# Two tiles normalised and transposed among the weight chunks, weights' maxima split up, and a tile loop written out, in the first stage of a graph attention kernel

**Profiler page.** One profiled execution on the slowest core, in us unless ns is written; L12 is line 12 of the kernel. 1 busy time (PEld: TensorE's weight loads), 2 busy tenths in 40 slices (PEclk: granted clock), 3 DMA queues, 4 the chain that ended last, 5 costly groups with the idle time before them and its releaser, 6 DMA issues. The chain is left out here.

```text
span 1379.0 us, 29656 instructions
## 1 busy us (share of the span) xinstructions
PE 1286.6 (93%) x10194; PEld 901.0 (65%) x10194; DVE 1090.4 (79%) x2255; ACT 1005.8 (73%) x2253; POOL 675.7 (49%) x610
## 2 busy tenths in 40 slices
PE   7898887989999969999999999999998699999997
PEld 5776444544445458888888788888887244444553
DVE  6998899889873478888888788888886977777771
ACT  3666987886455568989988799989995566666661
POOL 1000731111227477777777777777773344444441
PEclk9898999999999999999999999999999899999999
DMA  7786486443365579999999999999999477777743
GB/s 257 240 300 203 147 310 207 159 163 126 119 222 177 229 262 390 386 366 378 365 384 363 391 395 381 366 355 350 382 366 359 153 186 190 192 188 188 197 104 53
DMA packets 110549, 363.62 MB, mean 264 GB/s; under 512 B 20204, under 2 KB 20988, under 8 KB 110148
## 3 DMA queue, kind: packets, MB, share of 16 engines
q0 software_dynamic: 66048, 225.15, 46.7%
q1 hardware_dynamic: 40996, 135.71, 28.7%
q10 hardware_dynamic: 3360, 0.91, 0.3%
HBM read 299.78 MB, written 72.85 MB: 270 GB/s over the span
## 5 line engine op out<-in xcount | busy, mean ns | idle before, releaser
L1786 PE MATMUL sum_ps<-xg,wgt 128*128 128x256 f16 x4992 | 560.7, 273 | 15.9 <-DMA xg<-d_xp,tables 7.4
L1757 ACT ACTIVATE wgt<-hot,tables 128x128 f16<-128x128 f16 x1664 | 502.3, 388 | 71.8 <-DVE hot L1701 64.1
L1786 PEld LDWEIGHTS sum_ps<-xg,wgt 128*128 128x128 f16 x4992 | 472.5, 98 | 72.5 <-DMA xg<-d_xp,tables 8.1
L1682 POOL DMA_INDIRECT xg<-d_xp,tables x404 | 415.9, 1030 | 128.3 <-issue 119.4
L1555 PE MATMUL xp_ps<-acc 128*128 128x512 f16 x1152 | 266.1, 382 | 9.0 <-DVE acc L1110 4.7
L1741 DVE TENSOR_TENSOR acc<-sum_ps,acc 128x1024 f32 x220 | 269.0, 1223 | 1.8 <-issue 1.6
L2184 PE MATMUL fmm_ps<-xg,tables 128*128 128x512 f16 x1200 | 263.1, 379 | 1.4 <-DVE tables L2013 1.4
L2184 PEld LDWEIGHTS fmm_ps<-xg,tables 128*128 128x128 f16 x1200 | 117.3, 98 | 137.9 <-issue 1.9
L1555 PEld LDWEIGHTS xp_ps<-acc 128*128 128x128 f16 x1152 | 108.6, 98 | 127.1 <-DVE acc L1145 5.2
L1712 DVE TENSOR_TENSOR wgt<-hot,tables 128x512 f16<-128x512 f16 x416 | 157.8, 419 | 0.0
L1740 DVE TENSOR_TENSOR zsum<-z_ps,zsum 128x8 f32 x220 | 36.3, 165 | 98.1 <-PE z_ps L1796 97.0
(11 more groups left out here) (326 smaller groups left out, 1600.0 us busy)
## 6 DMA issues: line engine op xcount, KB each, us to landing
d_xnT<-acc SPq DMA_DIRECT2D x25, 512.0 KB, 3.6
tables<-d_lo SPq DMA_DIRECT2D x40, 320.0 KB, 4.3
own_row<-d_own SPq DMA_DIRECT2D x25, 512.0 KB, 5.8
wdT<-in_x_dram SPq DMA_DIRECT2D x24, 512.0 KB, 5.1
acc<-d_xnT SPq DMA_DIRECT2D x24, 512.0 KB, 5.5
d_xp<-acc SPq DMA_DIRECT2D x24, 512.0 KB, 2.7
d_own<-acc SPq DMA_DIRECT2D x24, 512.0 KB, 4.2
xr<-in_x_dram SPq DMA_DIRECT2D x24, 512.0 KB, 7.3
```

What stands on the lines that cost most here:

```text
L1682: nc.gpsimd.indirect_dma_start(out=xg[s][u][:, :, :].rearrange("p a n -> p (a n)"), out_offset=None, in_=d_xp, in_offset=bass.IndirectOffs ...
L1757: last = nc.scalar.activation(wgt[k % WB][:, u, h, :], hot[k % TURN][:, u, :], ACT.Copy, scale=col(numT[:, h, :], u, q))
L1786: last = nc.tensor.matmul(sum_ps[s][:, h * C:(h + 1) * C], w[:, u, a * HEADS + h, :], x[u][:, b, h * C:(h + 1) * C], start=(u == 0 and h % ...
```

**Starting point.**

| what | value |
|---|---|
| median of 3 runs | 1380.45 us (1380.03 to 1382.31) |
| profiled execution | 1380.72 us, span 1379.0 us, granted clock 0.98 |
| busy share of the span | PE 93%, DVE 79%, ACT 73%, POOL 49% |
| 0 to 37 us (weights) | PE busy 26.52 us, DVE 25.64, ACT 14.55; DMA share 0.66 |
| 37 to 52 us | PE 13.91, DVE 13.30, ACT 8.59; clock 0.74; DMA 0.68 |
| 52 to 104 us (looped turns) | PE 49.73, DVE 50.48, ACT 35.81; clock 1.00; DMA 0.88, 298 GB/s |
| 104 to 130 us | PE 24.70, DVE 22.36, ACT 15.45; clock 1.00; DMA 0.55 |
| one part of the maxima; `hot_hi`; `hot_lo` | 1.14 us; 6.96 us; 1.29 us (DVE) |
| one tile: normalise, transposes, counts, logits | 1.24 us (ACT), 1.10, 0.58, 1.91 us (PE) |

**Reference program.**

```python
def layernorm(x):                                   # rows of 1024, eps 1e-5, no gain or bias
    return (x - mean(x)) / sqrt(var(x) + 1e-5)

# x (3125, 1024) f32, src and dst (50000,) int32, dst sorted
def gnn(x, src, dst, W, att_src, att_dst, bias):    # 4 heads of 256 columns
    xp = (x @ W).reshape(3125, 4, 256)
    a_src, a_dst = einsum(xp, att_src), einsum(xp, att_dst)      # one logit per node and head
    src, dst = concat(src, range(3125)), concat(dst, range(3125))
    e = leaky_relu(a_src[src] + a_dst[dst], 0.2)
    ee = exp(e - segment_max(e, dst)[dst])
    alpha = ee / segment_sum(ee, dst)[dst]
    return relu(segment_sum(xp[src] * alpha, dst).reshape(3125, 1024) + bias)

x = x + gnn(layernorm(x), ...)
x = x + quantised_linear(layernorm(x), weight, bias)   # blocks of 32 on an fp6 grid, 1024 x 1024
```

**Change tried.** VectorE takes the maxima of weight chunks 0 and 1 before it makes the digits of dst, and the statistics of tile 0 before `hot_hi`. Chunks 2 to 4 come behind turn 0, chunks 5 to 7 and the rest of the maxima behind turn 2, the last reduction behind turn 3. VectorE's loop of turns 0 to 19 is written out, as the last four were. ScalarE takes root and normalised tile of tiles 0 and 1 among the weight chunks, and TensorE turns tile 0 ahead of the last transposes of `wa` and tile 1 behind them; the transpose of the maxima stands behind turn 2 on TensorE, their spreading behind turn 4. The loops of ScalarE and SyncE are as they were.

```diff
@@ VectorE
+            def part(c):
+
+                dve.wait_ge(w_in[c], 16)
+                return nc.vector.tensor_reduce(out=part_max[:, c:c + 1], in_=w[:, c, :], axis=AX.X, op=ALU.max,
+                                               apply_absolute_value=True)
+
+            part(0)
+            part(1)
             dve.wait_ge(dst_in, 16 * 3)
...
+            stat(0, 0, 0)
             hots(hot_hi[:, :, :], dhi[:, :, :], HPAD, 32).then_inc(hi_ready, 1)
 
-            stat(0, 0, 0)
-
-            for c in range(KC):
-                dve.wait_ge(w_in[c], 16)
-                last = nc.vector.tensor_reduce(out=part_max[:, c:c + 1], in_=w[:, c, :], axis=AX.X, op=ALU.max,
-                                               apply_absolute_value=True)
...
+            def largest_of_all():
+
+                dve.wait_ge(bias8_in, 16)
+                nc.vector.tensor_reduce(out=bias_most[:, :], in_=bias8[:, :], axis=AX.X, op=ALU.max, apply_absolute_value=True)
+                for c in range(5, KC):
+                    last = part(c)
+                own.link(last)
...
+                dve.wait_ge(wa_kept, 1)
+                nc.vector.tensor_reduce(out=largest[:, 2:3], in_=wa[:, :, 0:HEADS].rearrange("p c v -> p c v"), axis=AX.XY, op=ALU.max,
+                                        apply_absolute_value=True).then_inc(largest_ready, 1)
+
+            def most_of_all():
+
+                dve.wait_ge(most_turned, 1)
+                own.link(nc.vector.tensor_reduce(out=most[:, :], in_=small_ps[0:3, 2 * P:3 * P], axis=AX.X, op=ALU.max))
+                nc.vector.tensor_scalar(most_row[:, :], ident[0:3, 0:3], most[:, :], None, ALU.mult).then_inc(most_row_ready, 1)
...
-            with dve.Fori(0, TURNS - 1) as i:
-                back = own.enter(i, XS * (STAT_LINKS + ROOT_LINKS))
-                for j in range(XS):
-                    turn(i, j)
-            own.leave(back, TURNS - 1)
-            for j in range(XS):
-                turn(TURNS - 1, j, last=True)
+            for t in range(TILES - 1):
+                turn(t // XS, t % XS, last=(t // XS == TURNS - 1))
+                if t == 0:
+                    for c in range(2, 5):
+                        part(c)
+                if t == 2:
+                    largest_of_all()
+                if t == 3:
+                    most_of_all()
@@ ScalarE
-                if c == KC // 2:
+                if c == 3:
                     root(0, 0)
+                if c == 5:
+                    root(1, 1)
+                    norm(0, 0)
+                if c == 7:
+                    root(2, 0)
+                    norm(1, 1)
             keep_wa(KC - 1)
+            tile(0, 0, None)
             act.wait_ge(wa_turned, 1)
...
-            for t in range(XS):
-                turn(t, t, 16 if t == 3 else None, first=t)
+            for t in range(2, XS):
+                turn(t, t, 16 if t == 3 else None)
@@ TensorE
+            tile(0, 0)
+            pe.wait_ge(waT_kept, KC)
+            for c in range(KC):
+                last = nc.tensor.transpose(small_ps[:, c * 2 * HEADS:(c + 1) * 2 * HEADS], waT[:, c * P:(c + 1) * P],
+                                           ident[0:2 * HEADS, 0:2 * HEADS])
+            last.then_inc(wa_turned, 1)
+            pe.wait_ge(hi_ready, 1)
+            tile(1, 1)
+            counts(0, 0, True, False)
             pe.wait_ge(wa_kept, 1)
-            pe.wait_ge(largest_ready, 1)
-            nc.tensor.transpose(small_ps[0:3, 2 * P:3 * P], largest[:, :], ident[:, :]).then_inc(most_turned, 1)
-            tile(0, 0)
-            pe.wait_ge(most_row_ready, 1)
-            nc.tensor.matmul(small_ps[:, 3 * P:3 * P + 3], ones[0:3, :], most_row[:, :], start=True, stop=True).then_inc(most_spread, 1)
-            pe.wait_ge(hi_ready, 1)
-            turn(0, 0, start=True)
+            logit(0, 0)
             turn(1, 1)
             for t in range(2, TILES - 1):
                 pe.wait_ge(lg_kept, t - 1)
                 turn(t, t % 2, stop=(t == HBATCH - 1))
+                if t == 2:
+                    pe.wait_ge(largest_ready, 1)
+                    nc.tensor.transpose(small_ps[0:3, 2 * P:3 * P], largest[:, :], ident[:, :]).then_inc(most_turned, 1)
+                if t == 4:
+                    pe.wait_ge(most_row_ready, 1)
+                    nc.tensor.matmul(small_ps[:, 3 * P:3 * P + 3], ones[0:3, :], most_row[:, :], start=True, stop=True).then_inc(most_spread, 1)
```

More of the change, by code:

```diff
@@ L511, in _ @@
[L511 to L522, removed]
+            def largest_of_all():
[4 more added lines that the diff above has]
+                own.link(last)
+                own.link(nc.vector.tensor_reduce(out=largest[:, 0:1], in_=part_max[:, :], axis=AX.X, op=ALU.max))
+                nc.vector.tensor_scalar(largest[:, 1:2], bias_most[:, :], 2.0 ** -9, largest[:, 0:1], ALU.mult, ALU.max)
+                nc.vector.memset(zero_t[:, :], 0.0)
+                dve.wait_ge(wa_kept, 1)
+                nc.vector.tensor_reduce(out=largest[:, 2:3], in_=wa[:, :, 0:HEADS].rearrange("p c v -> p c v"), axis=AX.XY, op=ALU.max,
+                                        apply_absolute_value=True).then_inc(largest_ready, 1)
@@ L673, in _, with turn @@
                     keep_wa(c - 1)
-                if c == KC // 2:
+                if c == 3:
                     root(0, 0)
+                if c == 5:
[4 more added lines that the diff above has]
+                    norm(1, 1)
             keep_wa(KC - 1)
+            tile(0, 0, None)
             act.wait_ge(wa_turned, 1)
             nc.scalar.activation(wa[:, :, :].rearrange("p c v -> p (c v)"), small_ps[:, 0:KC * 2 * HEADS], ACT.Copy).then_inc(wa_kept, 1)
-            def turn(t, j, n, first=None):
+            def turn(t, j, n):
                 root(t + 1, (j + 1) % 2)
                 norm(t, j)
[L684 to L687, removed]
-            for t in range(XS):
-                turn(t, t, 16 if t == 3 else None, first=t)
+                tile(t - 1, (j + 1) % 2, n)
+                keep(t - 2, j % 2)
+            for t in range(2, XS):
+                turn(t, t, 16 if t == 3 else None)
             with act.Fori(1, TURNS) as i:
@@ L743, in _ @@
                 apply_w(c)
[L744 to L748, removed]
             def tile(t, s):
```

**Predicted.** The prediction took VectorE's turns to bound the first stage, not the transposes brought forward. It summed 0.3 us from the start and 1.9 us from the written-out loop to 2.2 us, giving 1378.2 us, range 1375.2 to 1381.0.

**Outcome.** New time over old: 1.0041, so close to no change.

| | before | after |
|---|---|---|
| median | 1380.03 us (1378.02 to 1384.74, 15 runs) | 1386.12 us (1382.76 to 1388.0, 15 runs) |
| ratio | | 1.0041, 95% interval 1.0031 to 1.0050 |
| profiled execution, span | 1380.72 us, 1379.0 us | 1383.44 us, 1381.7 us |
| turn 4 of VectorE starts | 48.51 us | 50.95 us |
| last root (L142) starts | 118.07 us | 120.92 us |

What follows compares the result with a forecast made beforehand.

Steps and rivals of the forecast that it cites:

- this wait, at some 4 us: VectorE, done with turn 3, waits some 4 us before turn 4: normalising 1.2, transposes 1.1, counts 0.6, logits 1.9.
- turn 4 start between 47.3 and 49.5 us: First stage: VectorE's turn 4 was to start then, against 48.51 us before, worth -1 to +1.2 us.
- turn 0 at 22 us: First stage: the second tile, 14.1 us to land, holds VectorE's turn 0 until about 22 us.
- five parts of the weights' maxima at 1.14: VectorE, first turns: five of eight parts, 1.14 us each, go behind turn 0 and into turn 2.
- the way to the other side: TensorE's lower clock lengthens the wait before turn 4 by 2 us, loads eat the loop's gain: 1382 us; slower 0.11.
- Half of the 3.7 us: VectorE's written-out loop: 16 turns at 3.26 instead of 3.49 us could give 3.7 us; 1.9 taken because of load waits.
- Tile 0's transposes: TensorE, first stage: the first two tiles are transposed about 5 us earlier, a lead not expected to last.

**Why the prediction was wrong.**

**The main cause.** The forecast was 1378.2 us (1375.2 to 1381.0); the kernel took 1386.12 us. The change puts one small dependence, the reduction of the transposed maxima, into the middle of a pipeline, and VectorE waits 5.20 us in it with turn 4 undone. TensorE transposes the maxima behind the logits of tile 2 (50.20 us); ahead of these stand the transposes of tile 3, which VectorE's turn 3 itself releases. VectorE then can't go on to turn 4, and TensorE runs dry for 4.11 us. Shown from both sides: with the reduction moved from behind turn 3 to behind turn 8 the kernel took 1379.04 us (ratio 0.9990) instead of 1386.12 us (1.0041), and with this one wait alone put into the kernel before, whose loop was written out, the ratio went from 1.0009 to 1.0033.

**Seen, and set against too much: turn 4.** The prediction named this wait, at some 4 us, and still let turn 4 start between 47.3 and 49.5 us against 48.51 before, as good as even. That is the step that failed first: turn 4 started at 50.95 us. The stated terms don't even give the range: turn 0 at 22 us, four turns of 3.26, five parts of the weights' maxima at 1.14 and the wait of 4 add up to 44.7 us, and no term names the 2.6 to 4.8 us on top. Six parts of the maxima were moved behind turn 0, not five (1.1 us). Turn 0 started at 23.88 us (1.9 us later). The reductions around the parts and the short waits of turn 2 were left out (about 2 us). The wait was 5.20 us (1.2 more): it was added up from durations at full clock (transposes 1.10, logits 1.91 us), but TensorE had been idle 2.74 us before it, and these took 1.94 and 2.39 us. With `hot_hi` put ahead of tile 0's statistics the logits took 3.58 us and the wait 6.39. Yet the size of the wait is not the point: put alone into the kernel before, it was 4.03 us, just as forecast, and cost 0.33% all the same.

**Put at nothing: what the wait does to TensorE.** The prediction had no term for the turns behind the wait, except in the way to the other side to which it gave little weight (TensorE at its lower clock, the loads eat the loop's gain, 1382 us). While VectorE stood, nothing of turn 4 was made, so TensorE stood idle 4.11 us, then made its logits in 3.42 us instead of 1.91, and VectorE waited 1.33 and 0.24 us for its counts. Turns 4 to 7 took 14.76 us against 13.85 before. The granted clock was 0.71 from 46 to 51 us and 0.64 from 54.5 to 59, means of 2.4 and 1.2 GHz. The profile before had shown it already: transposes of 1.97 us behind an idle stretch of 4.16 us. The Trainium skill, page TensorE: Matmul & The Clock Gate, section What's actually happening, says that TensorE's throttled state is the default and activity lifts it. The traces agree, with 0.71 and 0.64 behind the two idle stretches.

**The written-out loop: the turn was priced right, the gain was not there.** A free turn did take 3.25 to 3.26 us against 3.46 looped. Half of the 3.7 us was expected to stay, 1.9 us; but the 20 turns from turn 4 took 69.97 us against 69.56. In turns 8 to 23 only 0.5 us was gained (55.21 against 55.71 us), with waits of 0.65, 0.53 and 0.72 us for loads, and turns 4 to 7 lost 0.9. With the loop alone written out, turns 4 to 20 averaged 3.44 us against 3.49. A part of the reason is the order in which SyncE issues: a load whose buffer is free stands behind a store that waits for ScalarE's copy. With loads put ahead of the stores, and the reduction later, all waits for loads in the turns went (1.4 us with the reduction later alone) and the 20 turns took 67.61 us instead of 70.23. The Trainium skill, page DMA: Bandwidth & Descriptors, section Rules for kernel authors, has the rule to issue a transfer early and wait for it late. Putting the loads ahead is that rule applied, and the trace agrees: no wait for a load is left.

**Rightly foreseen.** Tile 0's transposes did come 5.03 us earlier and that did not last. That turn 0 can't start before tile 1 has landed was right too, only later than the 22 us forecast: with `hot_hi` ahead of tile 0's statistics, VectorE's wait for tile 0 (5.05 us) became one for tile 1 (5.02 us), and turn 0 started at 23.84 instead of 23.88 us.

**What stays open.** The forecast was 2.2 us faster, the medians show 6.09 us slower, 8.3 us apart. In the profiled executions the second stage starts 2.86 us later after the change, which explains 5.1 of them; the other 3.2 us stand in no trace. The profiled execution took 1383.44 us, at the low end of its runs (1382.76 to 1388.0). In the two other kernels with the wait behind turn 3 (`hot_hi` put first, and the wait alone in the kernel before), the last root came 3.4 and 3.1 us later than before and the second stage 4.5 and 3.2, so a longer first stage in other executions may be a part. Of the rest of the kernel, the second stage took 353.3 to 353.9 us and all behind the third 287.9 us in the traces of all eight kernels. The third, a gather of rows that no edit touches, took 605.8 us (before) to 610.4 us (with the reduction later). Whether it is a little longer whenever the first stage differs can't be told from one trace each. It would also bear on why the loop alone, 2.0 us earlier at the second stage, shows no gain in 12 runs.

**What to carry to other kernels.**

A wait of engine A for engine B inside a software pipeline is priced by everything that stands ahead of the awaited instruction in B's queue, and above all by whether any of that waits for A's latest step; if so the pipeline drains once, and then again on the other engine (here VectorE stood 5.20 us, then TensorE 4.11). A value that is needed only at the end should be picked up several turns after its producer can have run: here five turns later turned +0.41% into -0.10%, where the interval reaches zero. When forecasting, add up the stated terms once more and count what was moved: here the terms gave 44.7 us and the range began at 47.3. In a transfer queue, issue the load whose buffer is free ahead of the store that still waits for a computation.

**What the runs showed of the hardware.**

Behind an idle gap of TensorE of 2.74 us, eight transposes took 1.94 us instead of 1.09, and the mean granted clock from 46 to 51 us was 0.71. The price of such a gap is not fixed by its length. Behind the same gap of 4.11 us the eight transposes took 1.07 us after the change, but 1.94 us both with `hot_hi` put first and with the wait alone in the kernel before; the logits behind them took 3.42, 3.58 and 3.38 us instead of 1.91. A loop in registers cost VectorE 0.2 us a turn of ten instructions (3.46 against 3.26 us) where nothing else held it.
